# A two-layer graph transformer on one core: the table's products on 32 rows, types read ahead, the last part reordered

**Profile.** One profiled execution on the slowest core, in us unless ns is written; L12 is line 12 of the kernel. 1 busy time (PEld: TensorE's weight loads), 2 busy tenths in 40 slices (PEclk: granted clock), 3 DMA queues, 4 the chain that ended last, 5 costly groups with the idle time before them and its releaser, 6 DMA issues. The chain is left out here.

```text
span 8007.0 us, 77358 instructions
## 1 busy us (share of the span) xinstructions
PE 4287.0 (54%) x19359; PEld 3082.1 (38%) x19360; DVE 3611.2 (45%) x6709; ACT 1703.2 (21%) x4067; POOL 4060.6 (51%) x4128
## 2 busy tenths in 40 slices
PE   0138885555455555555368885554555555555434
PEld 0113234444444444444323333444444444444323
DVE  1224444444444444444545544444444444444444
ACT  0014441111111111111134442111111111111134
POOL 0543335555555555555334445555555555555553
PEclk9569996666666666666679997666666666666655
DMA  3147774444444444444446774444444444444410
GB/s 66 37 148 305 321 303 121 138 138 144 137 139 144 137 139 143 137 139 143 117 174 276 279 283 140 138 144 137 139 143 137 139 144 138 139 142 140 135 33 22
DMA packets 437457, 1224.41 MB, mean 153 GB/s; under 512 B 169857, under 2 KB 223109, under 8 KB 362224
## 3 DMA queue, kind: packets, MB, share of 16 engines
q0 software_dynamic: 233776, 852.10, 33.2%
q10 hardware_dynamic: 56448, 218.59, 7.4%
q1 hardware_dynamic: 147104, 152.21, 7.2%
HBM read 576.25 MB, written 718.61 MB: 162 GB/s over the span
## 5 line engine op out<-in xcount | busy, mean ns | idle before, releaser
L990 POOL DMA_INDIRECT kv_e<-table_d,row_s x1568 | 1520.9, 970 | 1160.7 <-issue 806.6
L990 POOL DMA_INDIRECT kv_e_<-table_d,row_s_ x1568 | 1518.0, 968 | 1164.1 <-issue 805.1
L1125 PE MATMUL qe_ps_<-q_w_,of_rank_ 128*128 (+1 forms) x3168 | 574.3, 341 | 358.0 <-issue 336.8
L1125 PE MATMUL qe_ps<-q_w,of_rank 128*128 (+1 forms) x3168 | 566.2, 338 | 362.8 <-issue 325.4
L1159 PE MATMUL sum_ps<-pv,to_rank 128*128 128x136 f32 x3136 | 635.2, 390 | 157.8 <-DVE pv L1077 157.8
L1159 PE MATMUL sum_ps_<-pv_,to_rank_ 128*128 128x136 f32 x3136 | 620.3, 383 | 147.0 <-DVE pv_ L1077 147.0
L1159 PEld LDWEIGHTS sum_ps<-pv,to_rank 128*128 128x128 f32 x3136 | 616.0, 294 | 186.2 <-issue 186.2
L1159 PEld LDWEIGHTS sum_ps_<-pv_,to_rank_ 128*128 128x128 f32 x3136 | 601.1, 287 | 175.4 <-issue 175.4
L1125 PEld LDWEIGHTS qe_ps_<-q_w_,of_rank_ 128*128 128x128 f32 x3168 | 499.8, 242 | 395.3 <-issue 393.3
L1125 PEld LDWEIGHTS qe_ps<-q_w,of_rank 128*128 128x128 f32 x3168 | 493.2, 239 | 401.3 <-issue 381.6
L855 PE MATMUL k_ps_<-edge_w_,kv_t_ 64*128 64x512 f32 x912 | 484.8, 643 | 27.0 <-ACT kv_t_ L819 24.7
(11 more groups left out here) (376 smaller groups left out, 7082.8 us busy)
## 6 DMA issues: line engine op xcount, KB each, us to landing
part_d<-sums ACTq DMA_DIRECT2D x98, 1088.0 KB
part_d<-sums_ ACTq DMA_DIRECT2D x98, 1088.0 KB
local_b<-local_d SPq DMA_DIRECT2D x100, 512.0 KB
local_b_<-local_d SPq DMA_DIRECT2D x100, 512.0 KB
kv_e<-table_d,row_s POOLq DMA_INDIRECT x1568
kv_e_<-table_d,row_s_ POOLq DMA_INDIRECT x1568
q_w<-q_d SPq DMA_DIRECT2D x100, 64.0 KB
q_w_<-q_d SPq DMA_DIRECT2D x100, 64.0 KB
```

What stands on the lines that cost most here:

```text
L990: pool.indirect_dma_start(out=kv_e[:, b, t, :], out_offset=None, in_=table_d, in_offset=bass.IndirectOffsetOnAxis(ap=row_s[:, b, t:t + 1], ...
L1125: last = pe.matmul(qe_ps[:, t * D:(t + 1) * D], of_rank[:, b, t, :], rows, start=True, stop=True)
```

**Timings so far.**

| | us |
|---|---|
| three runs | 8009.69, 8022.85, 8026.6 |
| median | 8022.85 |
| the profiled execution | 8008.91 |
| its span | 8007.0 |
| mean granted clock of TensorE | 0.687 of full |

**Reference program.**

```python
def gt_layer(x, ntype, etype, src, dst, Wk, Wq, Wv, Wa, Watt, Wmsg, pri, skip, g, b):
    k, q, v = (typed_linear(x, ntype, W).reshape(n, H, HS) for W in (Wk, Wq, Wv))
    kT = einsum('nhd,htdo->nhto', k, Watt)      # every node, every edge type
    vT = einsum('nhd,htdo->nhto', v, Wmsg)
    a = einsum('ehd,ehd->eh', kT[src, :, etype], q[dst]) * pri[:, etype].T / SQRT_D
    msg = vT[src, :, etype] * edge_softmax(a, dst, n)[:, :, None]
    hag = segment_sum(msg, dst)
    h = silu(typed_linear(hag, ntype, Wa))
    h = h * sigmoid(skip[ntype]) + x * (1 - sigmoid(skip[ntype]))
    return layernorm(h) * g + b
h = gt_layer(layer 0); h = gt_layer(layer 1)
out = layernorm(x + h @ ff_w + ff_b)
```

**Change tried.** It has three pieces. In the table stage `edge_w` becomes a 32 x 32 square for each type, so a product stands on 32 rows and makes 32 of a side's columns for 16 types at a time, again 512 columns. A tile has eight units a side; `unit` gives the row strip and the types, and of the units 2u and 2u + 1 the k and v products stand on four different strips. Each side has three banks; `turn_ps` and `qkv_ps` share one (`node_ps`), and in layer 1 the update's two banks become one (`shared`). Units 0 to 3 fill pieces 0 and 1, units 4 to 7 pieces 2 and 3, so two pieces are awaited, and complete, at a time.

The types are read by `load_types` ahead of the product: in layer 0 for tile n + 1 behind the first round of tile n, in layer 1 eight tiles ahead. `turn_h` moves ahead of the first round, `multiply_h` ahead of the third, `turn_kv` and the update's `multiply` ahead of the last.

In the last part each engine's loop runs over 27 turns, and in turn i each step is done for a group of its own, the oldest first; the aggregates have a ring of four buffers, `lin_ps` two banks, and some statistics two buffers. Update's semaphores have one set of names for both layers, so `clear` runs after layer 1 too.

```diff
-TG = 4
+ROWS = 32
+UNITS = 8
+BANKS = 3
-HALF = D // 2
+    def load_types(pe, k):
+        return [pe.value_load(block_t[0:1, 2 * k + b:2 * k + b + 1], min_val=0, max_val=NT - 1) for b in range(2)]
-    def by_type(pe, out, turned, w, k):
-        for b in range(2):
-            t = pe.value_load(block_t[0:1, 2 * k + b:2 * k + b + 1], min_val=0, max_val=NT - 1)
+    def by_type(pe, out, turned, w, types):
+        for b, t in enumerate(types):
...
-        def __init__(self, stack, tag, nd):
+        def __init__(self, stack, tag, nd, ring, shared):
+            self.banks = 1 if shared else 2
+            self.agg = sb(stack, tag + "_agg_s", [P, ring, GP, REC])
+            self.lin_ps = ps(stack, tag + "_lin_ps", [P, self.banks, 4, D])
+            self.tra_ps = self.lin_ps[:, 0] if shared else ps(stack, tag + "_tra_ps", [P, 4, D])
...
-        edge_w = sb(st, "edge_w", [P, 2, RT, HALF])
+        edge_w = sb(st, "edge_w", [P, 2, RT, ROWS])
-        k_ps = ps(st, "k_ps", [P, 2, 512])
+        k_ps = ps(st, "k_ps", [P, BANKS, 512])
+        node_ps = ps(st, "node_ps", [P, 4, D])
+        up = Update(st, "t", nd, 2, True) if l else None
+            def unit(a, i):
+                at = ((a + i // 2) % 2 + i % 2 * 2) * ROWS
+                return slice(at, at + ROWS), slice(i // 4 * (RT // 2), (i // 4 + 1) * (RT // 2))
...
-                        pool.wait_ge(s_kc, (n * NPC + q + 1) * 2)
+                        pool.wait_ge(s_kc, n * UNITS + (q // 2 + 1) * 4)
...
+                early = (LEAD + 1) * GP - 1 if up else 1
+                for k in range(early):
+                    types[k] = load_types(pe, k)
...
+                    for u in range(UNITS // 2):
+                        if u == 0 and n + 1 < NS:
+                            turn_h(pe, n + 1)
+                        if u == 1:
+                            if n + early < NS:
+                                types[n + early] = load_types(pe, n + early)
+                            if up and ahead < NGP and j == 1:
+                                up.turn(pe, ahead)
+                        if u == 2 and n + 1 < NS:
+                            multiply_h(pe, n + 1, types)
+                        if u == 3:
+                            if n + 1 < NS:
+                                turn_kv(pe, n + 1)
+                            if up and ahead < NGP and j == 1:
+                                up.multiply(pe, ahead, types)
+                        for i in (2 * u, 2 * u + 1):
+                            for a, (bank, s, s_copied) in enumerate(((k_ps, s_k, s_kc), (v_ps, s_v, s_vc))):
+                                rows, ts = unit(a, i)
+                                f = n * UNITS + i
+                                if f >= BANKS:
+                                    pe.wait_ge(s_copied, f - BANKS + 1)
+                                pe.matmul(bank[:, f % BANKS, :], kv_t[rows, n % 2, a, :],
+                                          edge_w[rows, a, ts, :].rearrange("p t o -> p (t o)"),
+                                          start=True, stop=True).then_inc(s, 1)
+            def fill(eng, copy, a, n, i, bank, s, s_copied):
+                qs = slice(i // 4 * 2, i // 4 * 2 + 2)
+                if i % 4 == 0 and landed + n:
+                    for q in range(qs.start, qs.stop):
+                        eng.wait_ge(s_piece[q], landed + 16 * n)
...
-        if l < L - 1:
-            clear([name for name in sems if name not in prep_sems | keep])
+        clear([name for name in sems if name not in prep_sems | keep])
...
+            for i in range(NGP + 8):     # POOL: gather group i, store group i - 8
...
+            for i in range(NGP + 6):     # TensorE
+                if 0 <= i - 5 < NGP:
+                    multiply_h(i - 5)
+                if 0 <= i - 1 < NGP:
+                    up.multiply(pe, i - 1, types)
+                if 0 <= i - 4 < NGP:
+                    turn_h(i - 4)
+                if i < NGP:
+                    up.turn(pe, i)
+                if i + 1 < NGP:
+                    load_group(i + 1)
...
+            for i in range(NGP + 8):     # ACT, each under its own range check
+                up.squash(act, i - 1); up.norm(act, i - 3); norm_y(i - 7); up.root(act, i - 2)
+                root(i - 6); copy_h(i - 4); up.copy_turned(act, i)
...
+            for i in range(NGP + 8):     # DVE, likewise
+                invert(i - 7); up.invert(dve, i - 3); up.scale(dve, i - 4); up.gate(dve, i - 2)
+                up.normalise(dve, i); sums(i - 6)
```

More of the change, by code:

```diff
@@ L859, in fill @@
-            def fill(eng, copy, a, n, g, bank, s, s_copied):
-                q, rows = g // 2, half_of(a, g)
-                if g % 2 == 0 and landed + n:
-                    eng.wait_ge(s_piece[q], landed + 16 * n)
-                eng.wait_ge(s, n * (RT // TG) + g + 1)
-                copy(piece[:, q, :, a * D + rows.start:a * D + rows.stop],
-                     bank[:, g % 2, :].rearrange("p (t o) -> p t o", t=TP)).then_inc(s_copied, 1)
+                            pe.wait_ge(s_pri, u // 2 * 2 + 2)
@@ new lines, in fill @@
+            def fill(eng, copy, a, n, i, bank, s, s_copied):
+                rows, ts = unit(a, i)
+                qs = slice(i // 4 * 2, i // 4 * 2 + 2)
+                if i % 4 == 0 and landed + n:
+                    for q in range(qs.start, qs.stop):
+                        eng.wait_ge(s_piece[q], landed + 16 * n)
+                eng.wait_ge(s, n * UNITS + i + 1)
+                copy(piece[:, qs].rearrange("p q t f -> p (q t) f")[:, :, a * D + rows.start:a * D + rows.stop],
+                     bank[:, (n * UNITS + i) % BANKS, :].rearrange("p (t o) -> p t o", o=ROWS)).then_inc(s_copied, 1)
@@ L910, in _ @@
                     ahead, j = n // GP + LEAD, n % GP
[L911 to L912 removed]
+                    for i in range(UNITS):
+                        fill(act, act.copy, 1, n, i, v_ps, s_v, s_vc)
                         if n + 1 < NS:
[L914 removed]
+                            if i == 1:
                                 copy_h(act, n + 1)
[L916 removed]
+                            if i == 3:
                                 copy_qkv(act, n + 1)
[L918 removed]
+                            if i == 5:
                                 copy_kv(act, n + 1)
[L920 to L921 removed]
+                        if up and ahead < NGP:
+                            if i == 2 and j == 1:
                                 up.copy_turned(act, ahead)
[L923 removed]
+                            if i == 7 and j == 1:
                                 up.squash(act, ahead)
[L925 to L927 removed]
+                            if i == 5 and j == 2:
+                                up.root(act, ahead)
+                        if up and i == 2 and j == 0 and LEAD < ahead <= NGP:
                             up.norm(act, ahead - 1)
```

226 lines of the change are left out of this document (96 added, 130 removed).

**Outcome.** Faster: a run takes 1.6% less time than it did.

The changed kernel takes 7886.08 us (median of 8 runs, 7879.24 to 7905.51) against 8016.57 us (10 runs): a ratio of 0.9843, 95% interval 0.9832 to 0.9853. The forecast was 7815, the range 7720 to 7950: the side and the range hold, but only 130 of the 208 us came. The profiled execution took 7896.6 us, its span 7894.7.

The account below looks back on a forecast made before the run. TensorE was taken to bound the table stages and a chain the last part. Terms -57 - 68 - 5 - 78 + 6 = -202 us from 8008.9 gave 7807, the median put 8 us higher: 7815, range 7720 to 7950.

Parts of the forecast that it names:

- Layer 0's table, -57 forecast: Layer 0's table stage: 11.2 us a tile instead of 12.2 over 57 tiles, 57 us less.
- the sum is 11.2 us a tile: Layer 0's table: one round trip of a half of `piece`, from copies to landed write, sets 11.2 us a tile.
- TensorE would be no bound: Table stages: with four products beside each other, TensorE needs at most 9.0 us a tile, reads included.
- Layer 1's table, -68 forecast: Layer 1's table stage: round trip plus the update's copies, 12.6 us a tile against 13.8, 68 us less.
- the fourth rival: Table stages: TensorE's granted clock falls as it is less busy, making the kernel slower, about 8130 at share 0.6; chance 0.08.
- 524 us times the share: Cost of the low TensorE clock held for a share of both table stages; from 0.39 it eats the whole gain.
- Lead-in, -5: Two groups updated ahead of layer 1's first tile: by-type products without their reads, halved edge_w included, 5 us less.
- Last part, -78 forecast: Last part: 27 overlapped turns, 214 us against 292, 78 us less.
- 42 + 9: Last part's end: eight emptying turns take 42 us, and the last store stands some 9 us ahead of the span's end.
- Seven fill the pipe: Last part's first seven turns, without the out-projection, about 7 us each and a little more later: 51 us.
- Clear, +6: Semaphores cleared after layer 1 too, ahead of the last part: 6 us more, at most 9.5, at least 0.
- the rival where the tables stay as they were: Table stages: round trip as long as the old tile, 12.2 and 13.8 us, only the last part gains: 7940; chance 0.20.

Follow-up runs that it names:

- the kernel with both edits: Changed kernel with four halves of `piece`, two groups of gathered aggregates instead of four, 21 gathers of x moved to turns 5 to 11: 7684.4 us, ratio 0.9541.

**Why the prediction was right and where it missed.**

Where the time of the profiled execution went, from the earlier trace rows and the windows after: start of the first table +1.7, layer 0's table 696.3 to 683.1 = -13.2, edges and layer 1's lead-in +0.9, layer 1's table 788.2 to 734.0 = -54.2, from there to the last part's first normalisation 2837.4 to 2844.8 = +7.4, last part 300.8 to 245.9 = -54.9. Together -112.3, which is 8008.9 - 7896.6.

- **Layer 0's table, -57 forecast, -13 came.** The step "the sum is 11.2 us a tile" named the right loop and was mis-sized by 0.8. Averaged over the records of copies, scatters and landings of layer 0: fill 2.9 us (3.1 forecast), to the issue 0.9 (0.8), issue to landing 7.8 (7.3), and 0.4 between landing and the next copy that I had at nothing: 12.0. The quickest full halves landed after 7.0 us; the others, as I read it, share the engines with the other half's writes, as with a third half under way the mean rose to 10.4. The Trainium skill's figure of 2.0 us and 436 GB/s (DMA: Bandwidth & Descriptors, Anatomy of one DMA) made a half an estimated 6.8 us; the landings measured here are slower, 7.8 us on the mean.
- **"TensorE would be no bound": wrong.** I took four rounds of 0.97 us; 119 of 228 rounds did not run as four, the clock was 0.80, and Vector waited 157 us for products beside 224 for landings. It was not the main bound: the 0.4 us above is what its lateness adds to the round trip of layer 0. With the reads put back, by six, layer 1 lost 1.8 us a tile, which the step excludes. That four run beside one another does hold: 1.17 us from 642.51 to the end of the last record at 643.68. My estimate of 1.26 us from the Trainium skill's 3.07 times for four packed products (TensorE: Matmul & The Clock Gate, Part 3) is a little above that.
- **Layer 1's table, -68 forecast, -54 came:** 12.8 for 12.6 us a tile. But I credited the round trip, and the runs credit the reads, which stood in TensorE's stream: the old products with early reads came to 12.92 us.
- **The clock** fell as the fourth rival said, to 0.80, a share of 0.4 at the low level. Its price, 524 us times the share, was wrong by far: at a share of 0.4 it says 210 us for both stages, and lifting the clock to 0.95 won 17 us in layer 0, where TensorE waits anyway.
- **Lead-in, -5: it came.** From the store of `part_d` (SyncE's timeline below, before) to the first table product layer 1 took 4080.6 - 4020.2 = 60.4 us before and 4070.0 - 4016.5 = 53.5 after. The stretch that holds it is 0.9 us longer all the same: from layer 0's table to that store, stages that the change leaves alone, it took 2807.3 us in place of 2799.5. Why is not shown.

```profile
4016.47 0.35 SPq L1236 DMA_DIRECT2D part_d<-part_f  x1
```

- **Last part, -78 forecast, -55 came.** Middle turns took 9.5 us for 10.1, and from the last of them to the span's end 7894.7 - 7846.6 = 48 us for 42 + 9: right. The term that failed is the fill, "Seven fill the pipe": 7741.8 - 7648.8 = 93 us for 51. One turn of it, between the copies at 7662.8 and 7699.9, took 37 us where I had about 7: TensorE's sequencer stood at 1.4 us an instruction, the reads among them that I had at 3.6 us and covered, and the tanh waited 30 us. With that stretch cut to 11 or 9 us the fill still took 69 and 77 us, so some 18 us or more of the miss has other causes, which stay open. The last part before did not have the stretch, with a first run of 18 gathers in place of 42; the start of the same trace did (last section).
- **Clear, +6:** 7.4 us for the stretch that holds it.

The forecast's own range, 7760 to 7880, ends 6 us under the time; the full range reached it through the weight on the rival where the tables stay as they were, and layer 0 came close to that. So that the range held is luck in part: the three large terms all came out short, by 44, 14 and 23 us.

**What to carry to other kernels.**

When a change takes the bound off one engine, follow the buffer behind it: the faster products paid 1.3 to 2.1 us a tile only after `piece` held a third half. Test the parts of a change apart, since here the small one (reads of a register value moved ahead) carried the gain of both tables and no run shows a gain of the large one by itself. And where GpSimd issues dozens of gathers without a pause while TensorE starts its work, try to break the run with a wait on progress: here it took the last part from 244 to 225 us.

**What was not expected of the hardware.**

During a long unbroken run of GpSimd's indirect gathers TensorE's sequencer fell to one instruction each 1.4 us, 13 to 23 us after the run's start until 1 to 5 us after its end, and semaphores of its products rose up to 28 us after their recorded end. In the last part it did so in every kernel with a first run of 24 to 42 gathers, for 9 to 36 us, and not before the change with one of 18; but a run of 12 had 3 such instructions in the kernel with both edits, so the length alone does not decide.

It does not hang on the last part's own work. The kernel before has it near its start, in a loop of 98 equal products with no wait between them, while GpSimd issues 45 gathers 1.25 us apart from 256.3 to 311.3 (timeline of TensorE in the kernel before):

```profile
269.70 5.25 PE L523 MATMUL pos_ps<-ones,seen 16*128 16x1 f32 x24
...
278.08 0.16 PE L523 MATMUL pos_ps<-ones,seen 16*128 16x1 f32 x1 [1.51 <-issue]
...
282.31 0.16 PE L523 MATMUL pos_ps<-ones,seen 16*128 16x1 f32 x1 [2.64 <-issue]
```

Until 19 us into that run the products start 0.21 us apart, then mostly 0.7 to 2.8 us. So the trace before could have warned of it.

Breaking the run took 19 us off the last part. Why TensorE slows is open: no run here separates the gathers' issue from their transfers, from the fetching of instructions (its queues moved one packet from 7664 to 7700) or from the recording of the trace itself.
